# Single-slot loads of the down-projection weight and no zeroing matmuls ahead of y

**Profiler page.** How to read it: one execution, slowest core, us unless ns; L and a number is a source line. 1 busy time by engine, 2 the same in 40 slices (tenths; PEclk the granted TensorE clock), 3 DMA queues, 4 the chain that set the end, 5 groups by cost and what they waited for, 6 DMA issues and landing times.

```text
span 2275.1 us, 25896 instructions; the slowest of 8 cores (2241.6 to 2275.1 us)
## 1 busy us (share of the span) xinstructions
PE 1834.3 (81%) x9392; PEld 860.3 (38%) x9556; DVE 407.4 (18%) x803; ACT 403.2 (18%) x679; POOL 285.0 (13%) x263
## 2 busy tenths in 40 slices
PE   0777879997687888998668688999768878899974
PEld 0343434442244444443224344444223434444321
DVE  0212121110121212210111312121002121221101
ACT  0131221110022132110102222111001312211001
POOL 2042332100012030000002112000000302100001
PEclk9977889999996879999979797999998778899998
DMA  9027099934410002223330101222441010122344
GB/s 175 10 31 100 6 131 157 170 99 146 144 37 20 19 10 87 79 77 102 123 127 28 38 1 47 84 79 70 146 151 54 10 37 1 38 75 74 99 142 139
DMA packets 125884, 179.97 MB, mean 79 GB/s; under 512 B 56752, under 2 KB 56768, under 8 KB 125376
## 3 DMA queue, kind: packets, MB, share of 16 engines
q1 hardware_dynamic: 71680, 151.02, 21.3%
q0 software_dynamic: 54080, 27.28, 10.7%
HBM read 188.76 MB, written 35.65 MB: 99 GB/s over the span
## 4 chain that ended last, share of the span: by engine, by line
PE 68%; DMA 15%; issue 6%; DVE 5%; POOL 3%; ACT 3%; DVEq 0%; SPq 0%; ACTq 0%; POOLq 0%
PE pF L736 14%; PE pF L744 13%; PE pF L414 11%; DMA wdr<-wd_scr 10%; PE pF L827 8%; PE pF L596 8%; PE pF L473 5%; DMA wo_bf<-woT 2%; PE pF L516 2%; PE pF L389 2%; DMA wgr<-wg_scr 2%; ACT v_tm L481 1%; PE pF L539 1%; DVE h1f L642 1%; PE pF L555 1%
## 5 line engine op out<-in xcount | busy, mean ns | idle before, releaser
L827 PE MATMUL pF<-wdr,h_fm 128*128 128x512 bf16 x1444 | 358.4, 398 | 128.1 <-DMA wdr<-wd_scr 126.2
L736 PE MATMUL pF<-x_fm,wgr 128*128 128x512 bf16 x1508 | 360.9, 380 | 12.3 <-DMA wgr<-wg_scr 7.0
L744 PE MATMUL pF<-x_fm,wur 128*128 128x512 bf16 x1500 | 359.6, 379 | 2.3 <-DMA wur<-wu_scr 0.2
L827 PEld LDWEIGHTS pF<-wdr,h_fm 128*128 128x128 bf16 x1472 | 141.8, 101 | 343.4 <-issue 209.2
L414 PE MATMUL pF<-x_fm,wqkv_bf 128*128 128x512 bf16 x1000 | 239.9, 403 | 16.8 <-DVE x_fm L399 10.0
L758 DVE TENSOR_TENSOR h_fm<-silu_s,pF 128x512 bf16<-128x512 bf16 x192 | 132.0, 688 | 530.8 <-PE pF L744 530.8
L736 PEld LDWEIGHTS pF<-x_fm,wgr 128*128 128x128 bf16 x1536 | 149.8, 98 | 192.6 <-issue 14.8
L744 PEld LDWEIGHTS pF<-x_fm,wur 128*128 128x128 bf16 x1536 | 150.1, 98 | 182.2 <-issue 1.7
L755 ACT ACTIVATE silu_s<-pF 128x512 bf16<-128x512 f32 x192 | 114.6, 597 | 548.3 <-PE pF L736 548.2
L596 PE MATMUL pF<-wo_bf,y_fm 128*128 128x512 bf16 x480 | 174.6, 543 | 9.8 <-issue 9.8
L695 ACT ACTIVATE sqs<-h1f 128x1024 bf16<-128x1024 f32 x64 | 67.3, 1052 | 645.8 <-DVE h1f L847 469.1
(11 more groups left out here) (80 smaller groups left out, 1032.5 us busy)
## 6 DMA issues: line engine op xcount, KB each, us to landing
wdr<-wd_scr SPq DMA_DIRECT2D x128, 512.0 KB, 3.6
wgr<-wg_scr SPq DMA_DIRECT2D x96, 256.0 KB, 2.7
wur<-wu_scr SPq DMA_DIRECT2D x96, 256.0 KB, 2.7
x_tm<-x SPq DMA_DIRECT2D x32, 512.0 KB, 4.2
out<-out_sb SPq DMA_DIRECT2D x32, 512.0 KB, 3.5
wqkv_bf<-wqkvT POOLq DMA_DIRECT2D x8, 768.0 KB, 25.4
wg_scr<-wgT POOLq DMA_DIRECT2D x24, 256.0 KB, 11.0
wu_scr<-wuT POOLq DMA_DIRECT2D x24, 256.0 KB, 11.5
```

What stands on the lines that cost most here:

```text
L736: last = e.matmul(pF[:, b, :], wgr[:, slot, kc, :], x1_fm[:, kc, t2 * 512:(t2 + 1) * 512], start=(kc == 0), stop=(kc == DC - 1))
L744: last = e.matmul(pF[:, b, :], wur[:, slot, kc, :], x1_fm[:, kc, t2 * 512:(t2 + 1) * 512], start=(kc == 0), stop=(kc == DC - 1))
L827: last = e.matmul(pF[:, 1 + 2 * j + n2, :], h_fm[:, hc, gc * P:(gc + 1) * P], wdr[:, slot, n2 * 512:(n2 + 1) * 512], start=False, stop=(id ...
```

**Old kernel.**

| what | value |
|---|---|
| median of 2 runs | 2275.75 us (2275.39 to 2276.12) |
| the profiled execution | 2276.66 us |
| its span, core 0, the slowest | 2275.1 us |
| spans of the eight cores | 2241.6 to 2275.1 us |
| TensorE busy (PE) | 1834.3 us, 81% |
| VectorE, ScalarE, GpSimd busy | 407.4, 403.2, 285.0 us |
| transfers | 179.97 MB, mean 79 GB/s |

**Task.**

```python
qkv = x @ Wqkv_w.T + Wqkv_b            # x [16, 2048, 1024], 16 heads of 64
q, k, v = split(qkv);  k = k / 8
scores = einsum('bhlm', q, k) * causal # no softmax
y = (scores @ v) @ out_w.T + out_b
x = layernorm(x + y)
gate, up = x @ (w_gate / 127).T, x @ (w_up / 127).T   # 3072 wide
x = layernorm(x + (silu(gate) * up) @ (w_down / 127).T)
```

**Patch.** Three things. `load_wd2`, which loads two blocks of `w_down` into two slots with one transfer of 512 KB, becomes `load_wd`, which loads one block into one slot with 256 KB, with a semaphore per slot. `wd_prefetch` is called after every block instead of every second, and the list of what it loads next holds single blocks, starting at the fifth; blocks that are still in their slots are skipped as before. The first four blocks are loaded one by one at the same places of the gate loop. And the two zeroing matmuls `y_zero` are no longer issued: the matmuls of `y_intra` that are the first to write a bank (heads with `pair % 4 == 0`, for the even heads in the lower and for the odd heads in the upper 64 partitions) have `start=True`, so they overwrite, and what follows adds. With `y_zero` gone, `s_upd` comes directly behind the output projection of the chunk before.

```diff
--- before.py
+++ after.py
@@ -355,12 +355,9 @@
                         wu_scr[i].rearrange("p (a b) -> p a b", a=DC)),
               reads=[r_scr_u[i]], writes=[r_wur[slot]], dma="d_wu%d" % slot)
 
-    def load_wd2(hc0, sp):
-        pl.op("sp", dma("sp", wdr[:, sp * 2:sp * 2 + 2, :],
-                        wd_scr[hc0:hc0 + 2].rearrange("a p d -> p a d")),
-              reads=[r_scr_d[hc0], r_scr_d[hc0 + 1]],
-              writes=[r_wdr[sp * 2], r_wdr[sp * 2 + 1]],
-              dma="d_wd%d" % sp)
+    def load_wd(hc, slot):
+        pl.op("sp", dma("sp", wdr[:, slot, :], wd_scr[hc]),
+              reads=[r_scr_d[hc]], writes=[r_wdr[slot]], dma="d_wd%d" % slot)
 
     def a_head_ops(seq, half, t, with_loader=False):
         tok0 = half * 1024 + t * 512
@@ -541,7 +538,7 @@
                            (pair % 4) * P:(pair % 4 + 1) * P],
                         v_tm[:, c, h * 64:(h + 1) * 64],
                         at_sb[:, at_slot(h), :],
-                        start=False, stop=(g == 0),
+                        start=(pair % 4 == 0), stop=(g == 0),
                         skip_group_check=True)
                 return last
             return y_intra
@@ -658,8 +655,6 @@
                 if early and 2 <= it <= 4:
                     early[0](it - 2)
             if c <= 3:
-                pl.op("pe", y_zero_f(), reads=[r_consts],
-                      writes=[rb[5], rb[6]])
                 if g < 15:
                     pl.op("pe", s_upd_f(c, g), reads=[r_k[c], r_v[c]],
                           writes=[rb[0]])
@@ -724,7 +719,7 @@
         if heads:
             heads.pop(0)[1]()
         if not first:
-            load_wd2(0, 0)
+            load_wd(0, 0)
         for i in range(H3C):
             slot = i % 2
             for t2 in range(2):
@@ -763,10 +758,10 @@
             if i + 2 < H3C:
                 load_gu(i + 2, slot)
             if not first:
-                if i == 0:
-                    load_wd2(2, 1)
-            elif i in (8, 10):
-                load_wd2(i - 8, (i - 8) // 2)
+                if i < 3:
+                    load_wd(i + 1, i + 1)
+            elif 8 <= i < 12:
+                load_wd(i - 8, i - 8)
             for _ in range(2):
                 if wconv:
                     wconv.pop(0)()
@@ -774,20 +769,17 @@
         groups = [(0, 1, 2), (3, 4, 5), (6, 7)]
         hc_orders = [list(range(H3C)), list(range(H3C - 1, -1, -1)),
                      list(range(H3C))]
-        pairs = []
-        for g2 in range(3):
-            rng = range(0, H3C, 2) if g2 != 1 else range(H3C - 2, -1, -2)
-            pairs.extend((g2, p) for p in rng)
-        widx = [2]
+        wd_order = [(g2, hc) for g2 in range(3) for hc in hc_orders[g2]]
+        widx = [4]
 
         def wd_prefetch():
-            if widx[0] < len(pairs):
-                g2, p0 = pairs[widx[0]]
+            if widx[0] < len(wd_order):
+                g2, hc2 = wd_order[widx[0]]
                 widx[0] += 1
-                resident = (g2 == 1 and p0 >= H3C - 4) or \
-                           (g2 == 2 and p0 < 4)
+                resident = (g2 == 1 and hc2 >= H3C - 4) or \
+                           (g2 == 2 and hc2 < 4)
                 if not resident:
-                    load_wd2(p0, (p0 // 2) % 2)
+                    load_wd(hc2, hc2 % 4)
 
         fin_q = []
 
@@ -836,8 +828,7 @@
                                 for n2 in range(2)]
                     pl.op("pe", dn_mm, reads=[r_hfm[hc], r_wdr[slot]],
                           writes=bank_res)
-                if idx % 2 == 1:
-                    wd_prefetch()
+                wd_prefetch()
                 if fin_q:
                     fin_q.pop(0)()
             for j, gc in enumerate(gcs):
```

**After the run.** The kernel now needs 4.8% less time.

The kernel after takes 0.9522 of the time before (95% interval 0.9495 to 0.955): medians of 2169.79 us (12 runs) and 2278.99 us (10 runs), some 109 us less. The profiled execution took 2157.64 us. Its slowest core, core 6, spans 2156.1 us, 119.0 less than core 0 in the earlier trace rows.

The account below looks back on a forecast made before the run. It took the down projection to be bound by late `w_down` transfers (126.2 us of waits), with VectorE waits in the chunk loop. 2276.7 - 111 (loads) - 19 (zeroing) - 17 (clock) = 2129.7, less 0.9, 2129 us; range 2080 to 2185.

Parts of the forecast that it names:

- the mechanism of the loads: Down projection: a slot reloads once its own block is done, the other three slots covering the load; 111 us saved.
- the price of the zeroing itself: Chunk loop: the state update runs inside the wait and `y_intra` replaces the zeroing matmul; 0.80 us less, 24 times, 19 us.
- the clock term: Chunk loop: output projection matmuls run more at 2.4 GHz; 17 us gained, half of core 0's 33.5 us lag behind core 2.
- First group: First token group of a down half: loads hidden with 0.6 us to spare; 31.0 us plus 1.0 allowance, 32.0 us.
- Change of group, order and price: Between down groups: loads and stores alternate in SP's queue; a store adds 1.45 us to a 2.7 us load next to it.
- Change of group, second group: Second down group: same order, blocks 5, 6 and 7 land at 9.6, 11.7 and 14.6 us; group 36.6 us.
- Third group: Third down group: loads still end last, 1.03 us a block, 16 blocks 16.5 us; group 32.1 us.
- The load itself: Down weight load of 256 KB on SP's queue: 2.7 us, taken from `wgr`.
- Rival 1: Down groups: single loads take as long as a pair's, 3.6 us; 32 us more over four halves, 2161 us; chance 0.15.
- The rule on large transfers: Skill page on DMA: asks for at least 1 MiB per DMA, speaking against splitting; its fit estimates 2.6 us for 256 KB.
- Zeroing and clock: Attention chunk loop: 19 us from dropping the zeroing matmuls plus 17 us from a higher clock in the output projection.
- The single loads cost nothing elsewhere: SP's queue and gate loop: 128 issues become 256, each under 0.5 us with waits; earlier in a half, nothing.

**Why the prediction came out as it did.**

Direction, range and the mechanism of the loads were right, and so was the price of the zeroing itself. Three readings of the down groups were not, and the clock term came out near for a reason that it did not have.

- *First group*: 32.7 us against 32.0, at clock 1.00, almost no wait. Right: three slots cover a load.
- *Change of group, order and price*: right. Loads and stores alternate, and a load next to a store was priced at 2.7 + 1.45 = 4.15 us; those of blocks 5, 6 and 7 take 4.19 us on average in the second groups and 4.25 in the third, over all eight cores.
- *Change of group, second group*: here a step failed. The forecast took the times of the stores from the third group ("same order"), 4.9, 7.1 and 9.9 us after the first matmul. They are issued at 6.2, 8.4 and 10.9, and this could be read from the trace of before, where they stand at 6.3, 8.4 and 11.2 (means over all cores). The first lines are of before, first matmul at 533.85, the others of after, first matmul at 523.59:

```profile
539.93 0.35 SPq L250 DMA_DIRECT2D out<-out_sb  x1
542.46 3.24 SPq L250 DMA_DIRECT2D out<-out_sb  x2
...
529.66 0.34 SPq L250 DMA_DIRECT2D out<-out_sb  x1
532.19 0.34 SPq L250 DMA_DIRECT2D out<-out_sb  x1
534.49 0.34 SPq L250 DMA_DIRECT2D out<-out_sb  x1
```

So blocks 5, 6 and 7, forecast at 9.6, 11.7 and 14.6 us, landed at 10.4, 12.7 and 16.3 in the first half of core 6. Its four second groups start block 7 at 16.1 us on average, 1.5 late, of the 2.4 that a group is too long.
- *Third group*: in the first half of core 6 block 8 starts at the forecast 15.6 us, but that is luck in part; over the four halves block 7 starts at 15.1 us on average, 0.4 late. The other 3 us lie behind it: from block 7 to the end 20.4 us pass instead of 17.4. TensorE waits 2.4 us in them, about the 2.7 of the forecast (16 blocks at 1.03 us instead of 0.86). Its matmuls take 18.0 us instead of 14.7, at a granted clock of 0.90 where the sum had 2.4 GHz throughout. As an estimate the clock is worth 1.6 of the 3.3 us (14.7/0.90 is 16.3); the rest was not taken apart.
- *The load itself* was mis-sized too. It was priced by `wgr`, 2.7 us, a load with little beside it; `wdr` takes 2.92 to 3.03 without a store. At 2.4 GHz a block in the third group would come to (0.86 + 0.16 + 3.03 + 0.4)/4 = 1.11 us instead of 1.03, 17.8 for 16, where 19.3 were measured. Since TensorE was slower, this does not show as more waiting; what the load and the clock are each worth alone stays open.
- *Rival 1* had loads of 3.6 us everywhere. By its working the three groups would be 33.4, 38.6 and 36.6 us, 434 over four halves; 32.7, 39.0 and 35.6 were measured, 429, and the forecast had 403. The time, 2170, is nearer to its 2161 than to 2129. But that is agreement in the number: the median load takes 3.0 us, and what made the second and third group longer are the two points above. Its 3.6 us and more are true only beside stores; a mean of 246 GB/s without stores was no evidence against that.
- *The rule on large transfers* that the prediction cites from the Trainium skill, "DMA: Bandwidth & Descriptors", would not have helped: 256 KB in 3.0 us do move fewer bytes per us than 512 in 3.6, as it says, and yet the stage gained 84.8 us, because it was short of cover and not of rate.
- *Zeroing and clock*: 36 us forecast on the slowest core, 37.2 measured, but 29 on average over the cores (24 x 1.22): the near match is luck, since the two numbers compare core 0 with core 6, each the one with the longest turns of its run. The direct saving was forecast at 0.80 us a turn, 19 us, and 0.74 was measured, 18. The rest, 24 x 0.55 = 13 us without the long turns, came with the clock, but not where the forecast put it: it was to show in the output projection, whose mean went from 543 only to 524 ns. Over all cores fewer blocks lie at 1.2 GHz (57 to 36%), fewer at 2.4 (30 to 18%), and the mean block stays at 5.2 us. What got faster is mostly the thin work between them. Two groups of the page, before and after, show it:

```profile
L516 PE MATMUL pF<-qk_fm 64*128 64x128 bf16 x512 | 58.5, 282 | 6.1 <-ACT v_tm L481 3.6
L539 PE MATMUL pF<-at_sb,v_tm 128*64 128x128 bf16 x512 | 46.5, 287 | 26.3 <-POOL at_sb L630 14.3 <-POOL at_sb L619 12.0
...
L593 PE MATMUL pF<-wo_bf,y_fm 128*128 128x512 bf16 x480 | 167.1, 524 | 8.5 <-issue 7.8 <-ACT at_sb L613 0.7
...
L513 PE MATMUL pF<-qk_fm 64*128 64x128 bf16 x512 | 46.0, 240 | 6.1 <-ACT v_tm L478 3.6
...
L536 PE MATMUL pF<-at_sb,v_tm 128*64 128x128 bf16 x512 | 39.8, 248 | 64.5 <-DVE h1f L639 37.1 <-POOL at_sb L627 14.3 <-POOL at_sb L616 13.1
```

- *The single loads cost nothing elsewhere that shows*: with them alone the turn of the chunk loop is 12.38 us against 12.37, and SP issued the last 17 loads of a group in 20.6 us without being the one waited for.

Of the 147 us of the sum, 119 came between the two profiled executions: 26 are missing in the down groups, 1 too many in the loop, 3 lost elsewhere. The median of after is another 12 us above its profiled execution.

**What to carry over.**

When a load is late, price it with what is in flight beside it, not by the same size elsewhere: here the same 256 KB took 2.7, 3.0 and 4.8 us. Read the times at which its neighbours are issued from the stage itself: the same store came 5.0 us after the first matmul of one group and 6.2 after that of another. Splitting the reload of this buffer cost nothing that the runs show, since the queue that issues it had time, and it gave every load more cover; ask then whether rate or cover is the next bound. Work that stood behind a wait cost its full time and more, the same work ahead of the wait nothing.

**What the runs showed of the hardware.**

- A load of 256 KB beside a 512 KB store on the same queue takes 4.15 to 4.80 us in the median instead of 2.9 to 3.0 (kernel after, core 6).
- With eight slots and stores beside them, seven loads under way land 0.97 us apart, 262,144 bytes in each, some 270 GB/s; each of them takes 5.9 to 8.2 us. With the stores held back, eight loads of the same place land 0.76 us apart, at 352 GB/s. The core's DMA engines are busy throughout in both (share 1.04 and 1.00).
- Taking 0.74 us of work out from behind the wait changed the granted clock of the work after it: the thin stretch had 0.95 or more in 55 of 192 turns before and in 142 after (53 with the single loads alone, 131 with the zeroing alone taken out), and 0.6 or less in 93 and 12. The blocks of the output projection became mixed instead: 7 and 90 of 192 lie between the two levels, fewer at 2.4 GHz and fewer at 1.2. Filling the one wait in the turn with work of either kind left the blocks as they were.
